# Five reads of the probability stacks with all four of their transfers in flight at once

## The chip, the cores and the metric

The program runs on all 8 cores of one Trainium2 chip. Each core computes 256 of the 2048 output rows by itself; no core waits for another. The time is that of the slowest core, in microseconds. A core has TensorE (PE), VectorE (DVE), ScalarE (ACT), GpSimd (POOL) and SyncE (SP); in this kernel SP does no arithmetic and issues nearly all transfers.

## The reference

One layer of a transformer for x of shape (1, 2048, 128) in float32, with attention of 16 heads of width 8 and a mixture of eight experts behind it:

```
xn = layernorm(x)
scores = q k^T / sqrt(8) + sigmoid(gate(xn)) * bias
bias[h,i,j] = sum_r softmax_r(li[i,r] + lj[j,r] + rel_b[r]) * logical_bias[h,r]      (3 classes r)
x = x + softmax_j(scores) v Wo^T + bo
xn = layernorm(x)
router = two-layer network on xn, softmax over 8 experts, the best 2 kept and normalized
x = x + sum_e weight_e * ((xn W1_e)[first half] * gelu((xn W1_e)[second half])) W2_e
```

For each pair of a query i and a key j, the bias needs the probabilities of two of the classes (the third follows from them). They are 256 x 2048 numbers per core and class, computed on the core and used as a matmul operand.

## The kernel before, in words

**Queries and steps.** A core's 256 queries are two tiles t of 128 (QT), each of two units w of 64 queries (UQ): units 0 and 1 are tile 0, units 2 and 3 are tile 1. The keys are 16 tiles of 128. A step k, from 0 to 63, is one unit against one tile of keys: PE adds the bias to the scores in PSUM (`bias`, L1393), the products of queries and keys (L1436), ACT takes the exponential (L796), and two steps later PE multiplies by the values (`times_v`, L1481). Beside the steps PE and DVE compute the maxima that shift the next units' scores (L1345, L993). Behind step 63 come the experts (`up` L1550, `down` L1564).

**Probability stacks.** The bias matmul wants the probabilities with 48 rows of each half of the partitions being (query within a block, part), and keys on the free axis. They are made in another layout: ACT and POOL compute `prob` (128 queries by 1024 keys by 2 classes), split it into a high and a low float16 part in `pp` (L566, L575, L718), SP writes `pp` to DRAM (`write_parts`, L382) and reads it back rearranged (`read_stack`, L384 to L398) into a stack. There is a stack for each tile t, half of the keys c and unit w; steps 0 to 7 of a unit use c = 0, steps 8 to 15 use c = 1. So stack (t, c, w) is first used at step 16(2t + w) + 8c: (0,1,1) at step 24, (1,0,0) at 32, (1,1,0) at 40, (1,0,1) at 48, (1,1,1) at 56. PE waits for a stack only in the step that first uses it (`bias_waits`, L1407 and L1408).

**How a stack is read.** `read_stack` waits until the parts are in DRAM (L390), and issues four transfers: for each half of the partitions, v = 0 and 1, one of 256 KB (L392, all four parts of eight queries a block) and one of 128 KB (L397, the two high parts again). The argument `paced` is true unless it is given: then each 128 KB transfer waits until the 256 KB one of the same half has landed:

```
for v in range(SIDES):
    if cols == WHOLE and paced:
        sp.wait_ge(s[f"{landed}{c}{w}{v}"], ST_INS * t + 16)
```

Without `paced` the four are issued one behind the other. Stack (0,0,1) is already read so, and the four quarter reads (QUARTERS) of stack (0,1,0) never wait here.

**What SP does in order** (L443 to L499, written out by hand). Each step waits for the one before: parts made, parts written, stack read, stack landed (`stack_landed`, L400), next parts; between these stand the loads of the experts' weights (`load_w1`, L420 to L433, into two buffers in turn; `load_w2`, L435 to L441). POOL splits each expert's W1 into two float16 parts as it arrives (`split_w1`, L637, L640, L643), and for the second tile of tokens computes two inverse roots: one before and one after the split of the last expert (L655 to L657). PE waits for an expert's split weights at L1540.

Of the kernel before, what the change touches and what calls it, by code (L numbers as in the profile page):

```python
# [199 lines left out]
def layer(nc, sb, sem, g):  # L200
# [4 lines left out]
    with ExitStack() as ctx:  # L205
# [143 lines left out]
        def half_of(t, c):  # L349

            return t * HALVES + c
# [5 lines left out]
        with nc.Block() as block:  # L357

            @block.sync
            def _(sp):  # L360
# [19 lines left out]
                def write_parts(t, c, w, cols=WHOLE):  # L380
                    k, mine = half_of(t, c), slice(w * UQ, (w + 1) * UQ)
                    sp.dma_start(p_dram[k, mine, :, cols], pp[mine, k % 2, :, cols]).then_inc(s[f"p_out{w}"], 16)  # L382

                def read_stack(t, c, w, written, cols=WHOLE, landed="st_in", paced=True):  # L384

                    k, mine = half_of(t, c), slice(w * UQ, (w + 1) * UQ)
                    whole = p_dram[k, mine, :, cols].rearrange("(b v i) a n -> v (i a) b n", v=SIDES, i=IB)
                    high = p_dram[k, mine, 0:4:2, cols].rearrange("(b v i) r n -> v (i r) b n", v=SIDES, i=IB)
                    blocks = slice(w * UB, (w + 1) * UB)
                    sp.wait_ge(s[f"p_out{w}"], 16 * written)  # L390
                    for v in range(SIDES):
                        sp.dma_start(stacks[t, c][v * SIDE:v * SIDE + WHOLE_ROWS, blocks, cols],  # L392
                                     whole[v]).then_inc(s[f"{landed}{c}{w}{v}"], 16)
# [3 lines that stand above are left out]
                        sp.dma_start(stacks[t, c][v * SIDE + WHOLE_ROWS:v * SIDE + ROWS, blocks, cols],  # L397
                                     high[v]).then_inc(s[f"{landed}{c}{w}{v}"], 16)  # L398

                def stack_landed(t, c, w, landed="st_in"):  # L400
                    for v in range(SIDES):
                        sp.wait_ge(s[f"{landed}{c}{w}{v}"], ST_INS * (t + 1))
# [17 lines left out]
                def load_w1(e):  # L420
                    if e == 0:
                        sp.wait_ge(s["xn"], FC * ON_DVE)
                        sp.wait_ge(s["xn_act"], FC * (CT - ON_DVE))
                    elif e == 1:
                        sp.wait_ge(s["kc"], FC)
                        sp.wait_ge(s["v_ps"], FC)
                        sp.wait_ge(s["b_ps"], 3 * FC)
                    else:
                        sp.wait_ge(s["w_lo"], W1_PIECES * (e - 1))
                    for half in range(2):  # L430
                        here = slice(half * F, (half + 1) * F)
                        sp.dma_start(w1raw[e % 2][:, here], w1[e, :, here]).then_inc(s[f"w1_in{e % 2}{half}"], 16)
                    sp.wait_ge(s[f"w1_in{e % 2}0"], 16 * (e // 2 + 1))  # L433
# [25 lines left out]
                write_parts(0, 1, 1)  # L459
                stack_landed(0, 1, 0, "st_late")  # L460
                load_w1(0)
                read_stack(0, 1, 1, 2)
                stack_landed(0, 1, 1)

                parts_made(1, 0)
# [1 line left out]
                sp.wait_ge(s["sum0"], FC // HALVES)  # L467
                sp.wait_ge(s["sum_last"], FC // HALVES)
                sp.wait_ge(s["sum1"], FC)
                read_stack(1, 0, 0, 4)  # L470
                write_parts(1, 0, 1)
                stack_landed(1, 0, 0)
                parts_made(1, 1)
                write_parts(1, 1, 0)
                sp.wait_ge(s["scores"], JC)
                read_stack(1, 1, 0, 5)
                sp.wait_ge(s["p_out1"], 16 * 3)
                write_parts(1, 1, 1)
                stack_landed(1, 1, 0)
                load_w1(1)  # L480
                read_stack(1, 0, 1, 4)
                stack_landed(1, 0, 1)
                load_w1(2)
                load_w1(3)
                sp.wait_ge(s["scores"], T + JC)
                read_stack(1, 1, 1, 4)
                stack_landed(1, 1, 1)
                load_w1(4)
                load_w1(5)
# [1349 lines left out]
```

## Time and profile before

| | us |
|---|---|
| median of 2 runs | 209.3 (209.03 to 209.58) |
| the profiled execution's own time | 209.64 |
| its span on the slowest core (core 5) | 207.9 |
| spans of the eight cores | 202.1 to 207.9 |
| PE busy | 191.4 (92% of the span) |
| DVE busy | 151.3 (73%) |
| ACT busy | 150.2 (72%) |
| POOL busy | 111.5 (54%) |

The span runs from the first to the last instruction of core 5; 1.74 us of the profiled execution's time lie around it. A busy share is an average over stages that differ: in the steps of the attention (about 58 to 160 us) and in those of the experts (160 to 205 us) PE hardly stops. The table below the change holds the rows in groups; times at the start of a row are microseconds from the start of the span.

### The profile page before, as it was taken

Reading aid. Unit: us, or ns where it says so; the run is one execution under the profiler, and the core shown is the slowest. Engines: PE = TensorE matmul, PEld = TensorE weight load, DVE = VectorE, ACT = ScalarE, POOL = GpSimd, SP = SyncE. Lnnn points to the kernel's source line nnn. Section 1 sums busy time; section 2 is a strip of 40 time slices with the busy share of each in tenths; the row PEclk is TensorE's granted clock in tenths of the full one; section 3 lists DMA queues with packets and bytes.
Section 4 is the critical chain, followed back from the end, with each engine's and each line's share of the span. In section 5 each row is a group of like instructions: output and inputs, shape, how many; then the busy total and the mean of one; then the engine's idle time right before and its main releaser. Section 6 shows DMA issues by size and latency. Waiting matters only on the chain.

```text
span 207.9 us, 8179 instructions; the slowest of 8 cores (202.1 to 207.9 us)
## 1 busy us (share of the span) xinstructions
PE 191.4 (92%) x3437; PEld 136.8 (66%) x3437; DVE 151.3 (73%) x386; ACT 150.2 (72%) x260; POOL 111.5 (54%) x184
## 2 busy tenths in 40 slices
PE   8799797979879999999999999999989899899994
PEld 8776224244247767667776777666656698898994
DVE  0598498599766999988999888854263578677673
ACT  2068999958795799998777776688877656555561
POOL 8943156595999724996300372971999039500000
PEclk9999997599985999999999999999999999999999
DMA  5900919244574275356756635433665500000000
GB/s 114 274 7 26 138 15 141 11 101 115 142 165 114 55 170 163 105 113 171 155 132 158 178 79 151 129 85 127 178 190 162 158 9 6 3 0 16 2 3 13
DMA packets 17429, 21.18 MB, mean 102 GB/s; under 512 B 3504, under 2 KB 11184, under 8 KB 16944
## 3 DMA queue, kind: packets, MB, share of 16 engines
q1 hardware_dynamic: 17248, 20.19, 39.4%
q10 hardware_dynamic: 144, 0.47, 1.1%
q8 instruction: 27, 0.44, 0.9%
q14 instruction: 10, 0.08, 0.1%
HBM read 14.69 MB, written 4.39 MB: 92 GB/s over the span
## 4 chain that ended last, share of the span: by engine, by line
PE 59%; DVE 15%; ACT 7%; issue 6%; DMA 5%; POOL 5%; SPq 1%; POOLq 0%; DVEq 0%; ACTq 0%
PE psO L1481 13%; PE psS L1393 9%; PE psS L1436 7%; DVE mx L993 7%; PE psM L1564 5%; PE psM L1345 5%; PE psS L1550 4%; PE psS L1329 4%; DMA xs<-x 3%; DVE mx L980 2%; DMA kst<-pst 2%; PE psO L1337 2%; ACT xn L796 2%; PE psS L1283 1%; POOL prob L643 1%
## 5 line engine op out<-in xcount | busy, mean ns | idle before, releaser
L796 ACT ACTIVATE xn<-psS 128x1024 f32<-128x1024 f32 x64 | 65.3, 1024 | 18.1 <-PE psS L1393 17.4
L993 DVE TENSOR_REDUCE mx<-psM 128x1 f32<-128x512 f32 x92 | 58.9, 684 | 7.4 <-PE psM L1345 6.5
L1345 PE MATMUL psM<-kst,qb 64*128 64x512 f16 x114 | 43.7, 402 | 4.1 <-DVE mx L980 2.1
L1481 PE MATMUL psO<-xn,V 128*17 128x128 f32 x1024 | 41.4, 280 | 0.1
L1436 PE MATMUL psS<-qb,kst 64*128 64x128 f16 x512 | 36.4, 220 | 0.9 <-issue 0.7
L1393 PE MATMUL psS<-acur,pst 48*128 48x64 f16 x768 | 31.4, 194 | 0.5 <-ACT xn L796 0.4
L1393 PEld LDWEIGHTS psS<-acur,pst 48*128 48x128 f16 x768 | 21.6, 96 | 11.5 <-issue 8.9
L1481 PEld LDWEIGHTS psO<-xn,V 128*17 128x17 f32 x1024 | 22.9, 97 | 8.5 <-issue 2.7
L1436 PEld LDWEIGHTS psS<-qb,kst 64*128 64x128 f16 x512 | 25.0, 96 | 1.3 <-issue 0.8
L849 ACT ACTIVATE G<-psS,b1s 128x128 f32<-128x128 f32 x43 | 15.5, 367 | 11.0 <-PE psS L1550 6.3
L1564 PE MATMUL psM<-pst,hid 128*128 128x128 f32 x128 | 21.1, 289 | 0.8 <-DVE xs L1198 0.5
L1185 DVE SCALAR_TENSOR_TENSOR hid<-psS,b1s,G 128x128 f32<-128x128 f32 x43 | 14.6, 348 | 7.7 <-ACT G L849 6.7
L1550 PE MATMUL psS<-xp,prob 128*128 128x128 f16 x258 | 20.2, 219 | 0.0
L1345 PEld LDWEIGHTS psM<-kst,qb 64*128 64x128 f16 x114 | 10.5, 95 | 13.7 <-DVE mx L980 6.9
L566 POOL TENSOR_TENSOR pp<-prob,pp 128x512 f16<-128x512 f32 (+1 forms) x7 | 16.8, 2407 | 4.4 <-ACT pp L718 4.0
L557 POOL TENSOR_TENSOR prob<-prob,ex 128x1024 f32<-128x1024 f32 x6 | 14.1, 2351 | 8.0 <-ACT ex L698 8.0
L1564 PEld LDWEIGHTS psM<-pst,hid 128*128 128x128 f32 x128 | 16.7, 191 | 1.6 <-issue 0.9
L1550 PEld LDWEIGHTS psS<-xp,prob 128*128 128x128 f16 x258 | 16.7, 98 | 1.1 <-issue 0.5
L980 DVE TENSOR_REDUCE mx<-psM 128x1 f32<-128x512 f32 x22 | 14.7, 685 | 2.2 <-PE psX L1345 1.5
L1329 PE MATMUL psS<-xT,dJb 128*128 128x512 f32 x24 | 14.3, 681 | 1.6 <-DMA kst<-pst 1.5
L637 POOL TENSOR_SCALAR xT<-xT 128x256 f32<-128x256 f32 x16 | 6.0, 401 | 17.3 <-DMA xT<-w 17.3
L1283 PE MATMUL psS<-ones 128*128 128x128 f32 x60 | 10.2, 343 | 2.1 <-DVE mv L901 1.1
(210 smaller groups left out, 335.9 us busy)
## 6 DMA issues: line engine op xcount, KB each, us to landing
p_parts<-pp SPq DMA_DIRECT2D x7, 512.0 KB, 4.4
pst<-p_parts SPq DMA_DIRECT2D x10, 256.0 KB, 3.7
xs<-w SPq DMA_DIRECT2D x8, 256.0 KB, 3.4
xT<-w SPq DMA_DIRECT2D x8, 256.0 KB, 4.1
pst<-w SPq DMA_DIRECT2D x4, 512.0 KB, 4.4
pst<-p_parts SPq DMA_DIRECT2D x14, 128.0 KB, 3.0
kst<-pst SPq DMA_DIRECT2D x12, 128.0 KB, 4.3
xs<-x SPq DMA_DIRECT2D x4, 256.0 KB, 7.6
```

The lines of the kernel that those rows point to most:

```text
L566: nc.gpsimd.tensor_tensor(a[:, first:end, 1, cols], prob[:, t, c, first:end, cols], a[:, first:end, 0, cols], ALU.subtract).then_inc(s["lo ...
L796: nc.scalar.activation(ET[:, k % 2, :], psS[:, k % 2, :], ACT.Exp).then_inc(s["exps"], 1)
L849: nc.scalar.activation(G[:, n % PACE, :], banks[X2_BANKS[n % PACE]][:, 0:P], ACT.Gelu_apprx_tanh, bias=b1s[:, e, FT + ft:FT + ft + 1], sca ...
L980: nc.vector.reduce_max(mx[:, m:m + 1], max_banks[m % len(max_banks)], AX_X).then_inc(s["mxused"], 1)
L993: nc.vector.reduce_max(mx[:, job.m:job.m + 1], max_banks[job.bank], AX_X).then_inc(s["mxused"], 1)
L1329: nc.tensor.matmul(banks[row % 4], dJb[:, r, :], xT[:, cols(c)], start=True, stop=True).then_inc(s["b_ps"], 1)
L1345: nc.tensor.matmul(out, qb[side, n, gr].rearrange("p z i -> p (z i)"), kst[side, gr, cols(c)], start=True, stop=True).then_inc(s["mxs"], 1)
L1393: return nc.tensor.matmul(score_bank(k, v).rearrange("p (h i) -> p h i", h=HPS)[:, :, at:at + IB], stacks[t, c][side, b, jj * P:(jj + 1) * P],
L1436: ins = nc.tensor.matmul(score_bank(k, v)[:, gr * P:(gr + 1) * P], kst[side, gr, j * P:(j + 1) * P], qb[side, n, gr].rearrange("p z i -> p ...
L1481: ins = nc.tensor.matmul(psO[32 * r:32 * r + VW, a * P:(a + 1) * P], V[:, j, at, :], ET[:, k % 2, at * P:(at + 1) * P], start=j == 0 and a ...
L1550: ins = nc.tensor.matmul(banks[bank][:, 0:P], w1p[:, e, wpart, here], xp[:, xpart, t, :], start=k == 0, stop=k == 2)
L1564: ins = nc.tensor.matmul(banks[SUM_BANK][:, 0:P], hid[:, to % 2, ft, :], w2s[:, e, ft, :], start=ft == 0, stop=ft == FT - 1)
```

## The change

Five of the six `read_stack` calls that pace their two pairs of transfers get `paced=False`. Each of them then has no wait between its four transfers: ten waits of SP go (two in each read). No transfer, size, buffer, order of the calls or wait of another engine changes, and stack (0,0,0) is still read two and two.

```
                 load_w1(0)
-                read_stack(0, 1, 1, 2)
+                read_stack(0, 1, 1, 2, paced=False)
                 stack_landed(0, 1, 1)
 ...
-                read_stack(1, 0, 0, 4)
+                read_stack(1, 0, 0, 4, paced=False)
                 write_parts(1, 0, 1)
                 stack_landed(1, 0, 0)
                 parts_made(1, 1)
                 write_parts(1, 1, 0)
                 sp.wait_ge(s["scores"], JC)
-                read_stack(1, 1, 0, 5)
+                read_stack(1, 1, 0, 5, paced=False)
                 sp.wait_ge(s["p_out1"], 16 * 3)
                 write_parts(1, 1, 1)
                 stack_landed(1, 1, 0)
                 load_w1(1)
-                read_stack(1, 0, 1, 4)
+                read_stack(1, 0, 1, 4, paced=False)
                 stack_landed(1, 0, 1)
                 load_w1(2)
                 load_w1(3)
                 sp.wait_ge(s["scores"], T + JC)
-                read_stack(1, 1, 1, 4)
+                read_stack(1, 1, 1, 4, paced=False)
                 stack_landed(1, 1, 1)
                 load_w1(4)
```

## Rows read from the trace of the kernel before

**Rows 1.** The page's first line, and the slowest core in the view of all cores.
```profile
span 207.9 us, 8179 instructions; the slowest of 8 cores (202.1 to 207.9 us)
...
core 5: 207.9 us, clock 0.967
```

**Rows 2.** Chain that ended last: shares of the span by engine and by line.
```profile
PE 59%; DVE 15%; ACT 7%; issue 6%; DMA 5%; POOL 5%; SPq 1%; POOLq 0%; DVEq 0%; ACTq 0%
PE psO L1481 13%; PE psS L1393 9%; PE psS L1436 7%; DVE mx L993 7%; PE psM L1564 5%; PE psM L1345 5%; PE psS L1550 4%; PE psS L1329 4%; DMA xs<-x 3%; DVE mx L980 2%; DMA kst<-pst 2%; PE psO L1337 2%; ACT xn L796 2%; PE psS L1283 1%; POOL prob L643 1%
```

**Rows 3.** Waits of PE: who was waited for, us in total, times, longest.
```profile
PE psM L1345 <- DVE mx L980: 2.1, 3, 1.4
PE psS L1329 <- DMA kst<-pst: 1.5, 1, 1.5
```

**Rows 4.** Stretches: length, busy us of the engines, PEclk granted, DMA share, GB/s.
```profile
99.00:111.00 12.00, 12.00 (x354) 8.89 (x348) 11.13 (x20) 8.54 (x10) 1.68 (x1) 1.00 0.55 127
...
148.00:160.00 12.00, 10.83 (x343) 7.52 (x339) 5.55 (x15) 8.99 (x13) 12.00 (x27) 1.00 0.63 181
```

**Rows 5.** SP's queue in order of time: start, us, line, transfers issued.
```profile
56.15 0.78 SPq L392 DMA_DIRECT2D pst<-p_parts  x2
56.97 0.90 SPq L397 DMA_DIRECT2D pst<-p_parts  x2
...
80.68 1.93 SPq L392 DMA_DIRECT2D pst<-p_parts  x2
...
88.06 0.46 SPq L382 DMA_DIRECT2D p_parts<-pp  x1
...
95.39 1.27 SPq L397 DMA_DIRECT2D ex<-p_parts  x2
...
105.65 0.88 SPq L392 DMA_DIRECT2D pst<-p_parts  x2
...
113.16 0.84 SPq L432 DMA_DIRECT2D xT<-w  x2
...
132.73 0.80 SPq L392 DMA_DIRECT2D pst<-p_parts  x2
...
141.02 0.83 SPq L432 DMA_DIRECT2D xs<-w  x2
```

**Rows 6.** DMA issues from 56 to 60 us (four in flight): KB, us to landing.
```profile
pst<-p_parts SPq DMA_DIRECT2D x2, 256.0 KB, 3.6
pst<-p_parts SPq DMA_DIRECT2D x2, 128.0 KB, 5.3
```

**Rows 7.** The same from 80 to 86 us (two and two).
```profile
pst<-p_parts SPq DMA_DIRECT2D x2, 256.0 KB, 3.7
pst<-p_parts SPq DMA_DIRECT2D x2, 128.0 KB, 2.8
```

**Rows 8.** First uses: matmuls from tile ex, and PE at step 40.
```profile
L1393 PE MATMUL psS<-acur,ex x256: 186/190/201, 111.5 to 147.9; 48*128 48x64 f16 x128
...
123.75 0.29 PE L1393 MATMUL psS<-acur,pst 48*128 48x64 f16 x6
```

**Rows 9.** POOL in order of time; idle before and releaser in brackets.
```profile
83.04 4.08 POOL L566 TENSOR_TENSOR pp<-prob,pp 128x2048 f16<-128x2048 f32 x1 [0.15 <-POOL pp L575]
...
96.59 4.08 POOL L566 TENSOR_TENSOR pp<-prob,pp 128x2048 f16<-128x2048 f32 x1
...
117.93 1.51 POOL L637 TENSOR_SCALAR xT<-xT 128x256 f32<-128x256 f32 x4 [17.25 <-DMA xT<-w]
...
144.86 1.51 POOL L637 TENSOR_SCALAR xs<-xs 128x256 f32<-128x256 f32 x4 [5.65 <-DMA xs<-w]
...
158.46 2.55 POOL L643 TENSOR_TENSOR prob<-xs,prob 128x256 f16<-128x256 f32 x4
168.73 0.19 POOL L187 TENSOR_TENSOR newton<-rstd 128x1 f32<-128x1 f32 x1 [7.71 <-DVE rstd L168]
```

**Rows 10.** The page's instruction queue (packets, MB, share), and PE's one long issue wait.
```profile
q8 instruction: 27, 0.44, 0.9%
...
155.90 0.40 PE L1436 MATMUL psS<-qb,kst 64*128 64x128 f16 x8 [0.70 <-issue]
```

More of the change, by code:

```diff
@@ L461, in _ @@
                 load_w1(0)
-                read_stack(0, 1, 1, 2)
+                read_stack(0, 1, 1, 2, paced=False)
                 stack_landed(0, 1, 1)
@@ L469, in _ @@
                 sp.wait_ge(s["sum1"], FC)
-                read_stack(1, 0, 0, 4)
+                read_stack(1, 0, 0, 4, paced=False)
                 write_parts(1, 0, 1)
@@ L475, in _ @@
                 sp.wait_ge(s["scores"], JC)
-                read_stack(1, 1, 0, 5)
+                read_stack(1, 1, 0, 5, paced=False)
                 sp.wait_ge(s["p_out1"], 16 * 3)
@@ L480, in _ @@
                 load_w1(1)
-                read_stack(1, 0, 1, 4)
+                read_stack(1, 0, 1, 4, paced=False)
                 stack_landed(1, 0, 1)
@@ L485, in _ @@
                 sp.wait_ge(s["scores"], T + JC)
-                read_stack(1, 1, 1, 4)
+                read_stack(1, 1, 1, 4, paced=False)
                 stack_landed(1, 1, 1)
```

## The prediction, made before the changed kernel ran

> **What bounds the kernel now.** I read the chain of waits first, since the change touches nothing but waits of SP. Of the span, PE has 59%, DVE 15%, DMA 5% [rows 2]. All of that 5% is two groups: the load of x and the copy of the keys, both before 60 us. No probability stack and no weight load is in it. The waits of PE say the same from the other side: the only one on a transfer is 1.5 us for the keys [rows 3], and the longest group of all is 2.1 us behind DVE's maxima. The stretches then show the pace: from 99 to 111 us PE is busy 12.00 of 12.00 us, and from 148 to 160 us 10.83 of 12.00, in both at a granted clock of 1.00, which is the level of 2.4 GHz [rows 4]. The five reads lie between 80 and 141 us [rows 5], so a gain must come through PE arriving at a stack too early, or through something behind SP's queue that is late. Both can be read off.
>
> **Cost of one read, paced and not.** From a read's first issue to the next issue behind its landing, SP's queue shows 80.68 to 88.06, 105.65 to 113.16 and 132.73 to 141.02: 7.4, 7.5 and 8.3 us [rows 5], mean 7.7; I take 7.7 for the other two reads too. Stack (0,0,1) is the model for the change: four in flight, issued from 56.15 to 57.87 [rows 5]. There the large pair took 3.6 us as ever, but the small pair 5.3 instead of 2.8 us [rows 6, 7]. Its last issue starts near 57.4, so it lands near 62.7, after 6.5 us. So a read gains about 7.7 - 6.5 = 1.2 us, not the whole first landing, because the small pair now queues behind the large one. Bounds: at the most the full wait for the first pair, which is 3.7 less the 0.9 us that issuing takes, so 2.8 us (if the small pair still took 2.8); at the least 0, or a loss of 1 us, if the 512 KB write that follows two of the reads (1,0,0 and 1,1,0) now shares the engines with all four and each small transfer takes a microsecond more than 5.3. I take 1.2, since the one read of the same size and shape gives it.
>
> The Trainium skill (DMA: Bandwidth & Descriptors, Anatomy of one DMA) puts about 2 us of every DMA down to fixed cost, most of it the wait for the write receipt. By that rule a second round in series costs 2 us, and five reads would shorten SP's queue by 10 us. The rows above, 5.3 against 2.8 us, speak for less. The same page (Rules for kernel authors) speaks against a change of this kind: two transfers to disjoint halves of the partitions share the same 16 DMA engines and serialize. By that rule the gain would be near 0.
>
> **Part by part, and what hides it.**
>
> Stack (0,1,1), first used at step 24. Step 32 starts at 111.5 and step 40 at 123.75 [rows 8], 12.2 us for eight steps, so step 24 is at about 99.3. The stack lands by 88.06 [rows 5]: 11 us early. On SP the write of parts (1,0) stands behind it, and those parts are ready when POOL ends L566, 83.04 + 4.08 = 87.12 [rows 9]. The write can move up by 0.9 us at the most.
>
> Stack (1,0,0), first used at 111.5 [rows 8]. Its last pair is issued until 95.39 + 1.27 = 96.7 [rows 5]; even with 5.3 us to landing that is 102.0, 9 us early. Behind it SP waits for parts (1,1), which POOL ends at 96.59 + 4.08 = 100.67 [rows 9]. That start is set by ACT and POOL, so of what was won until here nothing, or some tenths, passes this point.
>
> Stack (1,1,0), first used at 123.75, landed by 113.16: 10.6 us early [rows 5, 8]. Behind it stands the load of W1 of expert 1, for which POOL has been idle 17.25 us [rows 9]. So here the queue's 1.2 us go on to POOL.
>
> Stack (1,0,1), first used near 123.75 + 12.2 = 136; it is read between 117 and 125 us, over 10 us early. Stack (1,1,1), first used once the last matmul from tile ex at 147.9 is out, landed by 141.02: 6.9 us early [rows 5, 8], the smallest margin of the five. Two more times 1.2 us pass on to the weight loads. POOL, which waited 5.65 us for expert 4 until 144.86 [rows 9], begins about 3 x 1.2 = 3.6 us earlier, and from there works through experts 4 to 6 without a stop, so it ends at about 157.4 instead of 158.46 + 2.55 = 161.0.
>
> What is late next? The next thing on POOL is the inverse root at 168.73, released by DVE L168 after 7.71 us of idling [rows 9]. DVE gets there from PE's transposes and projections behind step 63. So POOL's 3.6 us end in that idle time, which grows to about 11.3 us. The split of expert 7, which is on the chain, stands behind this root in POOL's order and doesn't move. The sum is therefore 0 on the path: 0 (PE at five stacks) + 0 (POOL) + 0 (ten waits of SP, an engine that isn't on the path here).
>
> The profiled execution took 209.64 us (1.74 around the span of 207.9 [rows 1]), 0.34 above the median of 209.3. 209.64 - 0, less that 0.34, is **209.3 us**.
>
> **Rivals.**
>
> *Slower: the denser burst holds up the engines' own instructions.* These come over the same DMA engines, on a queue of its own with 27 packets and 0.44 MB [rows 10]. If one of them comes during a burst of four, it may be late, and an engine stops for it. The trace has one such stop of PE, 0.70 us at 155.90, released by nothing that the profile shows [rows 10], at the DMA rate of 181 GB/s, the highest of the stretches read [rows 4]. Price: 0.7 us a burst that hits, on the slowest core. One hit gives 210.0, all five 3.5 us and 212.8. It decides from the first hit on PE, since PE has no slack. Against it: the read that already has four in flight, at 56 us, shows no such stop. The Trainium skill (Runtime: NRT & Kernel Launch, Instruction fetch mechanics) calls the cost of crossing an instruction block mostly hidden, which speaks against it as well. Chance 0.13, of which 0.03 above 2%.
>
> *Faster, slightly: the weight loads and splits leave the last steps.* From 148 to 160 us POOL is busy all 12.00 us and DMA at 0.63, and PE loses 1.17 us against the quiet stretch before [rows 4]. If that loss came from the traffic, thinning it by 3.6 of 12 us would give back 0.4, and all of it 1.2 us: 208.1 to 208.9. Against it: 0.70 of the 1.17 is the one issue stop, and router work of the first tile falls in there. Chance 0.10.
>
> *Faster, fully: POOL's end sets the tail.* If some core's root waited for POOL rather than DVE, the 3.6 us would reach the end: 205.7 us, and with 2.8 us a read, 200.9. The 7.71 us of idling speak against it on the slowest core. Chance 0.02.
>
> *The change doesn't do what it says:* the four transfers take as long as two and two, the queue gains nothing. Time 209.3, not to be told from my forecast by the time, only by the trace. Chance 0.10.
>
> My forecast (queue shorter by 1 to 3 us each, time the same) has the remaining 0.65.
>
> **Numbers.** Two per cent of 209.3 is 4.2 us, about what a measurement can tell from no change. Cases that end within it: forecast 0.65, no effect 0.10, slightly faster 0.10, slower by up to five hits 0.10, sum 0.95; faster by over 2% 0.02; slower by over 2% 0.03. The two runs differ by 0.55 us and a new build may come out up to a microsecond off by its instructions' places, so forecast and no effect alone reach from 208.3 to 210.3. To hold the slight gain (208.1) less half the run spread, and two hits of the slower case (210.7) with it, I take 207.8 to 211.0.
>
> **What would show it.** Right: in the queue of SP the L392 and L397 rows of the five reads follow each other within a microsecond or two; small pair to landing near 5 us; the load of expert 4 at about 137.5 instead of 141.02; POOL's idle time before L187 at 168.73 about 11 us; no wait of PE on a stack. The term 1.2 is wrong if reads last 5 us or 8 us. The forecast is wrong if PE shows new issue stops between 80 and 141 us, if the steps from 99 to 148 us last longer than 12.2 us for eight, or if a wait of PE L1393 on pst or ex appears.

## The result

The change made the kernel slower, outside the range that was given. Over all executions the median went from 209.19 us (10) to 217.32 us (11 of the changed kernel, 211.46 to 221.16), 3.9%. Even the lowest of the eleven lies above the range. Over the executions that count as undisturbed alone (four of twelve of the changed kernel, the profiled one included) the ratio is 1.0186, with a 95% interval from 1.0119 to 1.0253, and this probably understates the loss, since what the change does to a core, a longer span at a lower granted clock, can pass for a disturbance. It is slower, then; whether by more than 2% these executions alone leave open. Beside each time stands the median span of a single core over all executions: 204.5 us before (200 cores), 209.05 us after (96 cores). The loss is on nearly every core, and the slowest of eight has more of it.

### The profile page after: what moved, and what is told of

Same layout as the page of the kernel before. It is cut to its first block, busy times and chain, and to the rows that moved or that the text cites. A ratio compares the mean times of both kernels' runs of the same rounds, so it can differ in the third digit from the quotient of the medians.

```text
span 214.6 us, 8179 instructions; the slowest of 8 cores (207.2 to 214.6 us)
## 1 busy us (share of the span) xinstructions
PE 192.0 (89%) x3437; PEld 136.4 (64%) x3437; DVE 156.9 (73%) x386; ACT 149.8 (70%) x260; POOL 111.5 (52%) x184
## 3 DMA queue, kind: packets, MB, share of 16 engines
HBM read 14.69 MB, written 4.39 MB: 89 GB/s over the span
## 4 chain that ended last, share of the span: by engine, by line
PE 53%; DVE 22%; ACT 7%; issue 6%; POOL 5%; DMA 4%; SPq 1%; POOLq 0%; DVEq 0%; ACTq 0%
PE psO L1481 12%; DVE mx L993 8%; PE psS L1393 8%; PE psS L1436 6%; PE psM L1564 5%; PE psM L1345 4%; PE psS L1550 4%; DVE hr L1088 4%; DVE mx L980 3%; PE psS L1329 2%; DMA kst<-pst 2%; DMA xs<-x 2%; PE psO L1337 2%; ACT xn L796 1%; POOL prob L643 1%
## 5 line engine op out<-in xcount | busy, mean ns | idle before, releaser
L993 DVE TENSOR_REDUCE mx<-psM 128x1 f32<-128x512 f32 x92 | 58.6, 683 | 7.1 <-PE psM L1345 6.4
L1345 PE MATMUL psM<-kst,qb 64*128 64x512 f16 x114 | 42.3, 387 | 4.1 <-DVE mx L980 2.0
L1481 PE MATMUL psO<-xn,V 128*17 128x128 f32 x1024 | 44.0, 291 | 0.2
L1436 PE MATMUL psS<-qb,kst 64*128 64x128 f16 x512 | 37.3, 226 | 0.1
L1481 PEld LDWEIGHTS psO<-xn,V 128*17 128x17 f32 x1024 | 23.6, 100 | 9.4 <-issue 3.6
L187 POOL TENSOR_TENSOR newton<-rstd 128x1 f32<-128x1 f32 x6 | 1.2, 193 | 25.9 <-DVE rstd L168 25.6
L1329 PE MATMUL psS<-xT,dJb 128*128 128x512 f32 x24 | 13.1, 627 | 1.6 <-DMA kst<-pst 1.5
```

The costliest lines, as they stand in the source:

```text
L993: nc.vector.reduce_max(mx[:, job.m:job.m + 1], max_banks[job.bank], AX_X).then_inc(s["mxused"], 1)
L1329: nc.tensor.matmul(banks[row % 4], dJb[:, r, :], xT[:, cols(c)], start=True, stop=True).then_inc(s["b_ps"], 1)
L1345: nc.tensor.matmul(out, qb[side, n, gr].rearrange("p z i -> p (z i)"), kst[side, gr, cols(c)], start=True, stop=True).then_inc(s["mxs"], 1)
L1436: ins = nc.tensor.matmul(score_bank(k, v)[:, gr * P:(gr + 1) * P], kst[side, gr, j * P:(j + 1) * P], qb[side, n, gr].rearrange("p z i -> p ...
L1481: ins = nc.tensor.matmul(psO[32 * r:32 * r + VW, a * P:(a + 1) * P], V[:, j, at, :], ET[:, k % 2, at * P:(at + 1) * P], start=j == 0 and a ...
```

## Profile after

The profiled execution took 216.39 us. First the page's first line, as in [rows 1]:

```profile
span 214.6 us, 8179 instructions; the slowest of 8 cores (207.2 to 214.6 us)
```

The same core in the view of all cores (span, mean granted clock):

```profile
core 5: 214.6 us, clock 0.960
```

And the shares of the chain of waits by engine, as in [rows 2]:

```profile
PE 53%; DVE 22%; ACT 7%; issue 6%; POOL 5%; DMA 4%; SPq 1%; POOLq 0%; DVEq 0%; ACTq 0%
```

DVE rose from 15 to 22% of the chain, DMA fell. No wait of PE on a stack has come. The reads in SP's queue (start, us, line) became shorter, as was forecast:

```profile
76.39 2.05 SPq L392 DMA_DIRECT2D pst<-p_parts  x2
78.48 0.90 SPq L397 DMA_DIRECT2D pst<-p_parts  x2
82.65 0.46 SPq L382 DMA_DIRECT2D p_parts<-pp  x1
...
100.87 0.97 SPq L392 DMA_DIRECT2D pst<-p_parts  x2
101.88 0.90 SPq L397 DMA_DIRECT2D pst<-p_parts  x2
...
106.69 1.83 SPq L432 DMA_DIRECT2D xT<-w  x2
...
122.72 0.80 SPq L392 DMA_DIRECT2D pst<-p_parts  x2
123.57 0.90 SPq L397 DMA_DIRECT2D pst<-p_parts  x2
129.41 1.91 SPq L432 DMA_DIRECT2D xs<-w  x2
```

The pairs now follow each other at once. The reads take 6.3, 5.8 and 6.7 us where they took 7.4, 7.5 and 8.3 [rows 5]: 1.1 to 1.7 us won a read. (Times on this core can't be set side by side: in the kernel before it was already 4.3 us later at the first of these reads, 80.68 against 76.39. What moved is therefore given below as a mean of the eight cores.) The new thing stands in PE's timeline (start, us, line; in brackets the idle time before and who ended it):

```profile
132.75 0.63 PE L1379 MATMUL psX<-cst,shpad 128*128 128x128 f32 x4 [2.69 <-DVE shpad L1003]
...
151.62 0.42 PE L1496 MATMUL psX<-cst,att 128*64 128x128 f32 x1 [5.00 <-DVE att L1027]
```

In [rows 3] PE's longest wait for DVE in total was 2.1 us. What DVE did at those times is in its timeline:

```profile
127.45 3.38 DVE L1058 TENSOR_SCALAR xn<-xs,mv,rstd 128x128 f32<-128x128 f32 x1
130.75 1.28 DVE L993 TENSOR_REDUCE mx<-psM 128x1 f32<-128x512 f32 x2
...
142.64 7.27 DVE L1088 TENSOR_SCALAR hr<-hr,mv,rstd 128x64 f32<-128x64 f32 x1
149.95 0.23 DVE L1090 TENSOR_TENSOR hr<-hr,cst 128x64 f32<-128x64 f32 x1
```

L1058 normalizes the first tile's tokens, L1088 the router's hidden layer: small float32 operations that read and write SBUF. On this core they took 0.65 and 0.32 us before:

```profile
132.02 0.65 DVE L1058 TENSOR_SCALAR xn<-xs,mv,rstd 128x128 f32<-128x128 f32 x1
142.43 0.32 DVE L1088 TENSOR_SCALAR hr<-hr,mv,rstd 128x64 f32<-128x64 f32 x1
```

POOL's timeline has, in the changed kernel, the cause beside them:

```profile
125.34 1.51 POOL L637 TENSOR_SCALAR xT<-xT 128x256 f32<-128x256 f32 x4
126.80 1.43 POOL L640 CAST prob<-xT 128x256 f16<-128x256 f32 x4
128.19 2.56 POOL L643 TENSOR_TENSOR prob<-xT,prob 128x256 f16<-128x256 f32 x4
133.66 1.51 POOL L637 TENSOR_SCALAR xs<-xs 128x256 f32<-128x256 f32 x4 [2.92 <-DMA xs<-w]
...
147.32 2.53 POOL L643 TENSOR_TENSOR prob<-xs,prob 128x256 f16<-128x256 f32 x4
175.46 0.19 POOL L187 TENSOR_TENSOR newton<-rstd 128x1 f32<-128x1 f32 x1 [25.60 <-DVE rstd L168]
```

L1058 ends at 130.83, the split of expert 3 at 130.75; L1088 ends at 149.91, the split of expert 6 at 149.85. DVE stands still until POOL has no more work at hand. Seven of the eight cores have an L1058 of 3.38 to 4.39 us, each ending 0.08 us behind that split. Before, POOL's splits stood elsewhere (core 5):

```profile
131.28 2.56 POOL L643 TENSOR_TENSOR prob<-xs,prob 128x256 f16<-128x256 f32 x4
133.81 1.50 POOL L637 TENSOR_SCALAR xT<-xT 128x256 f32<-128x256 f32 x4
```

The split of expert 2 lay over L1058, and at 142.43, when L1088 began on this core, POOL was idle. In the mean of the eight cores the split of expert 3 began at 132.0 us before and at 128.2 after, L1058 at 129.1 and 129.7: the order of the two changed.

The Trainium skill (SBUF — State Buffer, SBUF: two separate sides) says that VectorE and GpSimd share one pair of SBUF ports as an exclusive lock. The page has two cases in which they shut each other out for the length of one instruction: a VectorE operation in a two-port mode beside any GpSimd operation, and one with two inputs in SBUF beside a GpSimd operation that reads SBUF. The trace agrees that DVE is shut out, with the 0.08 us beside the end of POOL's work as its sign. It does not agree on the length: DVE stayed out over many of POOL's instructions (up to 14.96 us, below), and the measurement decides. That the ports are what the two engines meet at is the page's account; the runs show the meeting, not the place.

What an idle PE costs further is in the stretches (length, busy us of PE, PEld, DVE, ACT, POOL, granted clock, DMA share, GB/s):

```profile
118.00:128.00 10.00, 9.84 (x273) 7.09 (x270) 9.28 (x20) 7.42 (x10) 8.23 (x21) 1.00 0.61 173
128.00:140.00 12.00, 9.11 (x201) 6.03 (x203) 6.20 (x11) 5.54 (x10) 9.08 (x20) 0.76 0.43 130
...
146.00:152.00 6.00, 1.00 (x22) 0.49 (x21) 5.36 (x8) 0.62 (x1) 3.86 (x8) 0.95 0.59 161
152.00:158.00 6.00, 6.00 (x122) 3.90 (x121) 0.97 (x3) 3.61 (x6) 0.00 (x0) 0.50 0.39 114
```

After the 2.69 us of waiting the granted clock falls, to 0.76 in the mean of the stretch that holds it. After PE was busy for 1.00 of 6.00 us, it is 0.50, the level of 1.2 GHz, for the whole next stretch. In the mean of the eight cores the span grew by 5.55 us (204.24 to 209.79). PE's waits on other engines from 78 to 160 us grew by 2.78 (1.55 to 4.33), its issue waits (those that nothing in the profile released) by 0.30. The mean clock from 78 to 160 us fell from 1.00 on every core to 0.966, by my estimate 2.8 us of these 82. Together 5.9, so the balance closes within some tenths. The seven cores that waited for L1058 had 0.92 to 0.98 there; core 1, where it took 0.41 us, kept 1.00.

## Experiments

The times are medians over all executions (10 or more for e1, e3, e4, e6, e8 and e9, 5 for e5 and e7, 4 for e2, 3 for e12, 1 for e10 and e11); the ratio is taken as above; "core" is the median span of one core. L1058 is the range over the eight cores of the profiled execution (where the operation exists), issue the mean of PE's issue waits from 78 to 130 us. The kernel before ran beside each batch: 209.9 us and core 204.5 with e1 to e4, 208.9 and 204.2 with e5 to e8, 209.1 and 204.65 with e9 to e11, 208.8 and 204.25 with e12.

| kernel | us | ratio (95%) | core | L1058 us | issue us |
|---|---|---|---|---|---|
| after | 217.3 | 1.019 (1.012 to 1.025) | 209.05 | 0.41 to 4.39 | 0.51 |
| e1, first two reads | 210.1 | 1.003 (0.998 to 1.007) | 205.25 | 0.34 to 0.78 | 0.67 |
| e2, last three reads | 213.1 | none | 206.95 | 0.44 to 3.55 | 0.55 |
| e3, after, POOL held | 210.9 | 1.006 (1.002 to 1.011) | 206.2 | 0.34 to 0.66 | 0.79 |
| e4, before, POOL shifted | 211.8 | 1.004 (0.998 to 1.011) | 204.9 | 0.34 to 0.57 | 0.09 |
| e5, e3, writes later | 211.8 | 1.011 (1.003 to 1.019) | 207.75 | 0.34 to 0.64 | 1.78 |
| e6, before, POOL held | 210.0 | 1.004 (0.999 to 1.009) | 204.65 | 0.34 to 0.80 | 0.71 |
| e7, after, L1058 on ACT | 214.1 | 1.021 (1.013 to 1.028) | 207.45 | gone | 1.73 |
| e8, after, loads late | 212.8 | 1.013 (1.008 to 1.019) | 206.1 | 0.34 to 0.60 | 2.41 |
| e9, e8, two reads paced | 209.7 | 1.002 (0.997 to 1.007) | 204.65 | 0.34 to 0.88 | 0.22 |
| e10, after again | 218.4 | one execution | 211.55 | 0.34 to 4.21 | 2.21 |
| e11, before again | 208.9 | one execution | 204.35 | 0.33 to 0.69 | 0.22 |
| e12, buffers exchanged | 214.6 | 1.031 (1.023 to 1.039) | 209.0 | 0.33 to 4.33 | 1.79 |

**e1 and e2: which reads.** e1 has `paced=False` in the first two of the five calls only, e2 in the last three only.

> Two of the five reads alone with four in flight: stacks (0,1,1) and (1,0,0). Theory 1 (SBUF port): the time is lost where VectorE's L1058 or L1088, float32 operations from SBUF to SBUF, have to wait while GpSimd splits W1, and the change moved these splits by 8 us into their way. These two reads end at waits for parts that ACT and GpSimd set, so the load of expert 1 moves by less than 1 us: L1058 stays at 0.3 to 0.7 us and the time at 209.2, within 1 us. Theory 2 (transfers): four in flight slow something by themselves; two of five reads then cost about two fifths of the loss, 211 to 212.5 us.

> The other three alone: (1,1,0), (1,0,1), (1,1,1). Theory 1: nearly the whole loss, median 214 to 218 us, L1058 of 3 to 4.5 us on most cores, ending with the split of expert 3. Theory 2: three fifths, 213 to 215, without long L1058 rows.

e1 came out as theory 1 said: 205.25 against 204.5, no long L1058. e2 carries more, 206.95, with L1058 of 3.44 and 3.55 us on two cores and an L1063 of 4.49 us on a third. It is less than the whole 4.5, though, and its median of 213.1 lies below what theory 1 wanted (and in the range of theory 2). The two parts don't add up to the whole (0.75 and 2.45 of 4.55 us): the further forward the split of expert 3, the more often L1058 begins inside it. In the mean this split began at 132.9, 131.4 and 128.2 us in e1, e2 and the changed kernel, and L1058 began inside it on no, two and all eight cores.

**e3: the same transfers, POOL held.**

```diff
                 for e in range(1, E - 1):
+                    if e == 3:
+                        pool.wait_ge(s["xn2"], 1)
+                    if e == 4:
+                        pool.wait_ge(s["h0"], 4)
                     split_w1(e)
```

> All five reads with four in flight, and GpSimd held: the split of expert 3 waits until L1058 is done (semaphore xn2), that of expert 4 until L1088 is done (h0 at 4). Transfers as in the changed kernel until about 130 us. Theory 1: the loss goes away, L1058 and L1088 at 0.3 to 0.7 us on all cores, median 208 to 210. Theory 2: the loss stays, 214 to 218.

The long operations are gone on all cores. DVE and POOL of core 6, in two fences (L1062 here is L1058, moved by four lines):

```profile
127.45 0.34 DVE L1062 TENSOR_SCALAR xn<-xs,mv,rstd 128x128 f32<-128x128 f32 x1
```

```profile
127.87 1.51 POOL L637 TENSOR_SCALAR xT<-xT 128x256 f32<-128x256 f32 x4 [1.56 <-DVE xn L1062]
```

The median time, 210.9, is just above what theory 1 wanted. The median core fell from 209.05 to 206.2, so 2.85 of the 4.55 us belong to the meeting of DVE and POOL. Theory 2, that the transfers cost by themselves, explains at most the 1.7 us that are left.

**e4: paced reads, POOL's split of expert 2 set right before L1058** (`if e == 2: pool.wait_ge(s["rs0"], 6)` in the loop above, in the kernel before).

> The kernel before with its paced reads, and GpSimd's split of expert 2 held until VectorE has finished the root ahead of L1058 (rs0 at 6), so that L1058 comes 1.3 us after a split's start, behind which that of expert 3 is ready. No read is changed. Theory 1: L1058 waits 4 to 10 us on several cores, PE waits for shpad L1003 as in the changed kernel, median 213 to 220. Theory 2: 209.2, within 1 us, since the transfers are as before. If L1058 stays under 0.8 us, the order within a split isn't what decides.

The expectation failed: the median time was 211.8, below its 213 to 220, and the ratio of 1.004 shows no loss. L1058 stayed under 0.6 us, also on the three cores where it began inside the split of expert 2. But DVE was caught one operation later, at L1063 (L1065 here), on core 7; first DVE, then POOL:

```profile
135.06 14.96 DVE L1065 TENSOR_TENSOR xp<-xT,xp 128x128 f16<-128x128 f32 x1 [1.95 <-ACT xp L820]
150.06 0.23 DVE L1070 TENSOR_TENSOR hr<-psM,cst 128x64 f32<-128x64 f32 x1
```

```profile
133.65 1.51 POOL L637 TENSOR_SCALAR xT<-xT 128x256 f32<-128x256 f32 x4
...
147.27 2.54 POOL L643 TENSOR_TENSOR prob<-xT,prob 128x256 f16<-128x256 f32 x4
149.79 1.61 POOL L637 TENSOR_SCALAR xs<-xs 128x256 f32<-128x256 f32 x4
```

An operation that takes 0.29 us with POOL idle took 14.96, through two whole splits and more, with PE waiting 12.37 us behind it and a span of 217.9 us for that core. No read differs from the kernel before. So the meeting alone, without the change's transfers, can cost a core more than the change did. It is a matter of chance, too: on core 5 POOL worked from 126 to 153 us with one pause of 0.18, L1063 began at the same place in the split, and it took 1.58 us.

**e8: the same transfers, the loads of W1 held instead.**

```diff
+                sp.wait_ge(s["scores"], 34)
                 load_w1(1)
 ...
+                sp.wait_ge(s["scores"], 41)
                 load_w1(2)
 ...
+                sp.wait_ge(s["scores"], 52)
                 load_w1(4)
```

> The changed kernel, all five reads with four in flight, but SP holds the loads of W1 for experts 1, 2 and 4 until step 33, 40 and 51 of the scores, where they stood before. GpSimd's code is untouched, its splits come as late as before. Theory 1: L1058 at 0.3 to 0.8 us again, median core 205 to 206.5, median time 209.5 to 212. Theory 2: 209 and 217 remain, since every read still has four in flight.

L1058 is short on all eight cores, and PE's wait for shpad with it, though POOL's code is that of the changed kernel. What moved the splits was the time of the loads. The median core is 206.1, as in e3; the median time, 212.8, is just above the range of theory 1. What is left here shows in PE's timeline of core 5, span 212.4 us (`times_v` is L1484 here):

```profile
101.90 0.41 PE L1484 MATMUL psO<-xn,V 128*17 128x128 f32 x6 [1.96 <-issue]
...
113.35 0.40 PE L1484 MATMUL psO<-xn,V 128*17 128x128 f32 x3 [2.11 <-issue]
```

PE stops in the middle of a row of like matmuls, released by nothing. In the kernel before the sum of such waits between 78 and 130 us is 0.03 us a core (0.22 in e11, the same kernel again).

**e5, e6: is it the write beside the read; does the hold cost something?** e5 is e3 with `write_parts(1, 0, 1)` and `write_parts(1, 1, 1)` behind the landing of stacks (1,0,0) and (1,1,0); e6 is the kernel before with e3's two waits.

> GpSimd held as in e3 (splits of experts 3 and 4 behind L1058 and L1088), all five reads with four in flight, and the two 512 KB writes of parts (1,0,1) and (1,1,1) moved behind the landing of stacks (1,0,0) and (1,1,0) instead of beside it. Theory 1 (port, e3's hold) is the same in both. Theory 3: what e3 left of the loss, 1.7 us in the median core, is PE waiting for its own instructions, whose blocks of 16 KB came up to 4 us late behind a read of four transfers and a write. By it the issue waits of PE between 95 and 120 us (0.5 to 1.3 us each) mostly go and the median core falls from 206.2 to about 205. If they don't come from the burst, the median core stays at 206.2.

> The kernel before with its paced reads and the same hold of GpSimd as e3: the control for it. Theory 1: the kernel before also meets the port now and then, so the hold costs nothing and takes away executions above 212 us; median 208.5 to 210, median core 204 to 205. If the hold itself costs something (splits later by 3 us), the median core is 206, as in e3, and theory 3 isn't needed.

e5 failed: 207.75 instead of 205, and the issue waits rose from 0.79 to 1.78 us. Moving the 512 KB writes away from the reads doesn't take PE's delays away. e6 says that the hold costs little (204.65 against 204.2) and gains nothing either; its profile had issue waits of 0.71 us, 0.35 of it from a single one of 2.90 at 78 us, so these waits also come without the change, only more seldom.

**e9: two reads paced again.** e8 with the reads of stacks (1,0,0) and (1,1,0) as before.

> e8 (loads of W1 late) with the reads of stacks (1,0,0) and (1,1,0) paced two and two again; (0,1,1), (1,0,1) and (1,1,1) keep four in flight. In e8 the issue waits of PE between 78 and 130 us came to 2.4 us a core in the mean, against 0.03 in the kernel before, behind just these two reads. Theory 3 (PE's instruction blocks come late behind four transfers): they fall under 1 us a core, L1058 stays short as in e8, median core 204.5 to 205.5, median time 209 to 210.5. If the issue waits stay at 2 us, it isn't these reads that delay the blocks, and theory 3 stands without its place.

This came out: issue waits from 2.41 to 0.22 us, median core 204.65, the same as the kernel before beside it, ratio 1.002 (0.997 to 1.007). So the second part of the loss comes from four transfers in flight in these two reads. Three reads with four in flight and the splits in their old place cost nothing, and gain nothing.

**e7: L1058 off VectorE.** In the changed kernel VectorE computes only `offset = -mean * rstd` (128x1) for tile 0, and ScalarE does `activation(xn2, xs, Identity, bias=offset, scale=rstd)`.

> The changed kernel, GpSimd not held, with the one operation L1058 of tile 0 moved from VectorE to ScalarE (VectorE computes only the 128x1 offset). Theory 1: PE's wait for shpad L1003 of 3 to 4 us goes on all cores; L1063 and L1088 can still be caught. Median core 205.5 to 207 instead of 209.05, median time 211 to 214. Theory 2 (transfers alone): unchanged, 209 and 217.

The wait for shpad is gone on all cores, PE's waits on other engines from 78 to 160 us fell to 0.91 us in the mean (4.33 in the changed kernel, 1.55 before), and the median core is 207.45, just above the range, as is the median time of 214.1. What the profile shows in the way is the issue waits, 1.73 us.

**e10 and e11: both kernels again,** for eight more cores each.

> The changed kernel once more, for eight more cores. Theory 1: L1058 of 3 us or more on at least four of them wherever it starts inside the split of expert 3, ending within 0.1 us of that split's end.

> The kernel before once more. Theory 1: L1058, L1063 and L1088 under 2.5 us on at least seven cores. Theory 3: issue waits of PE between 78 and 130 us under 0.7 us a core in the mean.

e10 has L1058 of 3.47, 3.66, 4.21 and 3.50 us and one of 1.94, each until 0.08 or 0.09 us behind the split of expert 3. On core 5 it began inside that split too and took 0.56, so "wherever it starts inside" was too strong. On cores 0 and 1 the other mechanism leads; the issue waits of core 0:

```profile
99.13 0.41 PE L1481 MATMUL psO<-xn,V 128*17 128x128 f32 x6 [1.25 <-issue]
104.50 0.40 PE L1481 MATMUL psO<-xn,V 128*17 128x128 f32 x4 [0.86 <-issue]
111.94 0.61 PE L1481 MATMUL psO<-xn,V 128*17 128x128 f32 x3 [2.93 <-issue]
```

In the trace of this core the 16 KB blocks of the instruction queue began at 102.1, 107.6 (this one took 2.75 us) and 113.9; on core 0 of the kernel before at 103.4, 108.0 and 112.5, each under 1.2 us long. The blocks are 5.5 to 6.3 us apart instead of 4.5, and PE stops. The Trainium skill (Runtime: NRT & Kernel Launch, Instruction fetch mechanics) says that an engine fetches its instructions in 16 KB blocks through a DMA queue of its own while it executes, at a cost that is mostly hidden. Up to the change the trace agrees, with issue waits of 0.03 us a core. No name in the trace says that the blocks are PE's, but the times do: in the fourteen profiles PE has 226 issue waits of over 0.2 us between 78 and 160 us, and 222 of them end 1.2 to 1.75 us after a block has landed; of PE's 467 waits of that length on other engines 57 end there. (The 2.90 us in e6 is one of the four that don't.) A late block does not have to be a slow one: behind the first two stops above the blocks took 1.65 and 0.88 us. What holds it up is not shown. e11 came out as expected: L1058, L1063 and L1088 at most 0.89 us, issue waits 0.22.

**e12: does the place in memory decide?** The changed kernel with `w1raw` turned round (xT for the even experts, xs for the odd ones) and the waits of `load_w1` for both in front of expert 0.

> The changed kernel with the two raw buffers of W1 exchanged: experts 0, 2, 4, 6 now come into the space of xT and 1, 3, 5, 7 into that of xs. In the profiles so far L1058 took 0.34 to 0.88 us in all 53 cases in which it started inside a split out of xs (expert 2), and over 1.5 us in 14 of 20 in which it started inside one out of xT (expert 3), each time until 0.08 us behind that split's end. If the place in memory decides, L1058 inside the split of expert 3 is now short (under 0.9 us), and the median core falls to 206 to 207. If the place in the order decides (expert 3 is the last that GpSimd has at hand, and stands in L1058's way only when it comes early), it stays at 3 to 4.5 us on at least four cores, and the median core at 209 or more.

It isn't the memory: the median core is 209.0. On five cores L1058 began inside the split of expert 3; on four of them it took 1.98, 3.15, 4.33 and 3.27 us, again until 0.08 us behind its end (three of over 3 us, where the expectation had four), and 0.33 on the fifth. DVE, then POOL, of core 6:

```profile
132.54 4.33 DVE L1058 TENSOR_SCALAR xn<-xs,mv,rstd 128x128 f32<-128x128 f32 x1
```

```profile
134.24 2.55 POOL L643 TENSOR_TENSOR prob<-xs,prob 128x256 f16<-128x256 f32 x4
```

**All profiles together.** In the twelve other profiles that have L1058 (96 cores) it began 26 times with POOL idle (0.33 to 0.49 us), 53 times inside the split of expert 2 (0.33 to 0.88), and 17 times inside that of expert 3: 14 of these took over 1.5 us. (The expectation of e12 counts 20; there are 17.) Where it began in the second step of that split (L640), it was caught 9 times in 9. The three short ones began in the second or third of the split's twelve instructions, or in the last, where only 0.4 us of POOL's work was left; the longest, 4.39 us, began in the third too. The change moved expert 3's split from behind L1058 to over it. L1063 shows the same, in kernels with and without the change: over 1.5 us in 18 of 65 cases inside the split of expert 3, and in none of 39 inside those of experts 2 and 4.

## Why the prediction was wrong

- *PE's use of the stacks: 0.* Right. On none of the eight cores does PE wait for the transfer of a stack.
- *1.2 us a read.* Near: 1.1 to 1.7 us a read.
- *3.6 us for POOL's splits.* Too small. In the mean of the eight cores the load of expert 4 is issued 5.6 us earlier (137.2 to 131.6) and its split starts 6.0 us earlier (141.9 to 135.9). Of what the first two reads won, 1.1 us passed on to the third, where the prediction let nothing or some tenths pass; the other 4.5 were won from the third read on.
- *"So POOL's 3.6 us end in that idle time."* This is the step that failed. It asked only who waits for POOL's results, and there the answer was right: the idle time before L187 grew, though to 25.6 us on core 5 and not to 11.3. It didn't ask beside what POOL would now run. POOL's work is not only an input to others; while it runs, it takes something that DVE needs. Where the term was 0, it was 2.85 us in the median core (e3), by way of PE's waits for shpad and att and the lower clock behind them.
- *The clock: not priced.* A stop of PE was priced at its own length. By the estimate above about half of the growth of the spans in the profiled execution is the clock behind such stops, 2.8 of 5.55 us.
- *Rival "the denser burst holds up the engines' own instructions".* It was there with a chance of 0.13, and it happens: 1.5 to 2 us in the median core (206.1 in e8, against 204.65 in e9 and 204.2 in the kernel before beside e8). Its price was too low, since 0.7 us was taken from the one stop before, and the stops reach 1.25 to 2.93 us. The argument against it, that the four in flight at 56 us show none, didn't carry over to the reads at 90 and 102 us.
- *The range.* It was built from effects on one path. With eight cores and a stop that comes by chance, the slowest core has the worst draw of eight, and medians of the slowest move by more (8.1 us) than those of a core (4.55 us).
- *The view that could have said it.* The trace before has the sign: L1063, 0.29 us with POOL idle, took 2.12 and 2.11 us on two cores of the kernel before, until 0.15 us behind the split of expert 3. DVE, then POOL, of core 0:

```profile
135.55 2.12 DVE L1063 TENSOR_TENSOR xp<-xT,xp 128x128 f16<-128x128 f32 x1 [1.94 <-ACT xp L818]
```

```profile
134.95 2.57 POOL L643 TENSOR_TENSOR prob<-xT,prob 128x256 f16<-128x256 f32 x4
```

  DVE's maxima (L993), which read PSUM, show no such thing and could not warn.

The kernel before is the best of those that ran. e9 equals it; none beats it.

**Left open:** why the split of expert 3 catches DVE and that of expert 2 doesn't, when both overlap L1058 and are made of the same instructions; and why L1063 stayed under 1.5 us in 47 of 65 cases inside the split of expert 3. It wasn't tried to leave a gap between POOL's instructions. And of the issue waits it stays open why e5, with the writes moved, had more of them than e3 and a longer median core.

## What to carry to other kernels

Before moving work on an engine that "has slack", look at what runs on the other engines at its new place, and compare the durations of the same small operation with that engine busy and idle: a spread (0.29 to 2.1 us here) is a warning. When a wait is taken out of a DMA queue, follow the time to the first compute engine that starts earlier, and ask whom it disturbs. A pause between transfers can be worth its time if the engines' own instructions pass through it.

## What the runs showed of the hardware

- A small DVE operation from SBUF to SBUF can be kept out by POOL for as long as POOL has work in a row: 3.4 to 4.5 us often, 7.27 and 14.96 us once each, all but the last ending within 0.15 us of the end of a split. Whether it happens depends on which of POOL's splits it begins in.
- Behind a stop of PE of 2.69 us the granted clock was 0.76 in the mean of the 12 us around it; behind 6 us with PE busy for 1.00 it was 0.50 for the next 6. The core that did not wait for DVE's L1058 kept 1.00 from 78 to 160 us.
- PE's waits that nothing in the profile releases end, in 222 of 226 cases, 1.2 to 1.75 us after a 16 KB block of the instruction queue has landed, and last up to 2.93 us in these. With two more reads in flight four at a time they rose from 0.22 to 2.41 us a core (e9, e8).
